# Router in batches of seven tiles, and expert results added to the output by adding scatters

**Profiler page.** One profiled execution on the slowest core, in us unless ns is written; L12 is line 12 of the kernel. 1 busy time (PEld: TensorE's weight loads), 2 busy tenths in 40 slices (PEclk: granted clock), 3 DMA queues, 4 the chain that ended last, 5 costly groups with the idle time before them and its releaser, 6 DMA issues. The chain is left out here.

```text
span 6362.3 us, 104068 instructions
## 1 busy us (share of the span) xinstructions
PE 5048.5 (79%) x25004; PEld 3452.3 (54%) x25014; DVE 3640.2 (57%) x6664; ACT 2640.6 (42%) x6588; POOL 3308.4 (52%) x3737
## 2 busy tenths in 40 slices
PE   0999988887999999999996676767777776519980
PEld 0555555556888888888885343422222224416650
DVE  8883333336888888888884655544444444522224
ACT  0778665555666666666663223200000000102220
POOL 1777555556677777777773011047777773140006
PEclk9999998998999999999998788889999997559995
DMA  6556655556777777777777231247777775053337
GB/s 263 214 211 240 223 199 199 206 194 222 253 255 254 251 254 253 254 253 252 255 250 239 91 130 73 87 139 208 208 208 208 208 208 120 31 191 115 115 113 226
DMA packets 402642, 1252.62 MB, mean 197 GB/s; under 512 B 64477, under 2 KB 78001, under 8 KB 401713
## 3 DMA queue, kind: packets, MB, share of 16 engines
q0 software_dynamic: 219200, 721.66, 34.8%
q1 hardware_dynamic: 120048, 296.28, 12.8%
q10 hardware_dynamic: 63360, 234.32, 11.4%
HBM read 844.25 MB, written 407.76 MB: 197 GB/s over the span
## 5 line engine op out<-in xcount | busy, mean ns | idle before, releaser
L748 POOL DMA_INDIRECT p_got<-table_a,p_words x880 | 908.4, 1032 | 575.4 <-DMA p_words<-rows 255.2
L327 POOL DMA_INDIRECT rows<-p_stage,p_index x784 | 795.2, 1014 | 638.0 <-ACT p_stage L454 425.4
L1381 PE MATMUL p_ps_a<-p_got,p_hot 128*128 128x512 f32 x1760 | 826.8, 614 | 317.9 <-DMA p_got<-table_b,p_index 217.3
L1353 POOL DMA_INDIRECT p_got<-table_b,p_index x880 | 841.3, 956 | 311.7 <-issue 231.3
L776 PEld LDWEIGHTS p_ps_a<-p_hot,p_m 128*128 128x128 f32 x5280 | 728.5, 191 | 233.2 <-issue 0.6
L351 PE MATMUL p_ps_w<-p_wf,p_h 128*128 128x512 f32 x1568 | 832.6, 612 | 0.0
L811 ACT ACTIVATE p_hot<-p_hot,p_words 128x128 f32<-128x128 f32 x2640 | 820.3, 389 | 14.4
L1381 PEld LDWEIGHTS p_ps_a<-p_got,p_hot 128*128 128x128 f32 x1760 | 322.0, 193 | 818.2 <-issue 749.5
L861 DVE SCALAR_TENSOR_TENSOR p_sums<-p_sums,edge_keep,p_ps_a 128x1024 f32 x441 | 564.4, 1280 | 350.6 <-PE p_ps_a L779 350.6
L779 PE MATMUL p_ps_a<-p_hot,p_m 128*128 128x128 f32 x5280 | 733.9, 275 | 0.0
L776 PE MATMUL p_ps_a<-p_hot,p_m 128*128 128x128 f32 x5280 | 731.8, 275 | 0.0
(11 more groups left out here) (293 smaller groups left out, 7500.1 us busy)
## 6 DMA issues: line engine op xcount, KB each, us to landing
p_words<-rows ACTq DMA_DIRECT2D x440, 520.0 KB, 3.7
rows<-p_zeros SPq DMA_DIRECT2D x98, 520.0 KB, 2.6
packed<-p_zeros SPq DMA_DIRECT2D x53, 512.0 KB, 7.6
p5b_rows<-packed SPq DMA_DIRECT2D x106, 256.0 KB, 2.6
results<-p5b_y SPq DMA_DIRECT2D x106, 256.0 KB, 2.0
agg<-p_sums SPq DMA_DIRECT2D x49, 512.0 KB, 4.3
p_agg<-agg SPq DMA_DIRECT2D x49, 512.0 KB, 5.3
p_got<-table_a,p_words POOLq DMA_INDIRECT x880, 4.2
```

Source lines behind the costliest of these rows:

```text
L327: nc.gpsimd.indirect_dma_start(out=io["rows"], out_offset=bass.IndirectOffsetOnAxis(ap=index[:, k, c:c + 1], axis=0), in_=stage[:, k, c, : ...
L748: nc.gpsimd.indirect_dma_start(out=got[:, u, c, :], out_offset=None, in_=io["table_a"], in_offset=bass.IndirectOffsetOnAxis(ap=words[:, u, ...
L1353: nc.gpsimd.indirect_dma_start(out=got[:, k, c, :], out_offset=None, in_=io["table_b"], in_offset=bass.IndirectOffsetOnAxis(ap=index[:, k, ...
L1381: nc.tensor.matmul(ps_a[:, g, :], hot[:, u % 2, c, :], got[:, u, c, :], start=(c % 2 == 0), stop=(c % 2 == 1)).then_inc(spent, 1)
```

**Timings so far.**

| stage | from, to | what is busy |
|---|---|---|
| batches of the router | 5354 to 5503 | PE 16.44 of 20 us, granted clock 0.50 |
| ranking and places, all tokens at once | 5503 to 5541 | VectorE 19.13 of 20 us |
| scatters to `packed` | 5541 to 5666 | GpSimd 15.13 of 20 us, 204 GB/s |
| experts, first transfer to last matmul | 5677 to 6185 | PE 95.88 of 100 us, granted clock 1.00 |
| gathers, weighing and output | 6185 to 6362 | GpSimd 53.51 of 80 us, 224 GB/s |

**Task.**

```python
def _L1_ffn_ref(x, router_w, router_b, W1, b1, W2, b2):   # 8 experts, 2 per token, hidden 256
    logits = xf @ router_w + router_b
    probs = jax.nn.softmax(logits, axis=-1)
    sel_w, sel_idx = jax.lax.top_k(probs, TOP_K)
    sel_w = sel_w / (jnp.sum(sel_w, axis=-1, keepdims=True) + 1e-09)
    comb = comb.at[jnp.arange(n)[:, None], sel_idx].add(sel_w)
    h = jax.nn.gelu(jnp.einsum('nd,edf->nef', xf, W1) + b1[None], approximate=False)
    y = jnp.einsum('nef,efd->ned', h, W2) + b2[None]
    out = jnp.einsum('ne,ned->nd', comb, y)
...
x = x + _L1_ffn_ref(_layernorm(x, axis=-1)[None], ...)[0]
```

**Patch.** The router now works batch by batch: behind the logits of a batch it ranks the experts, counts, and finds the places of that batch, and scatters the batch's rows to a region per expert in a new list `moe`, whose rows also carry the eight weights and the token's number. The counts of a batch are formed on PE after the logits of the next batch. The last tile of a region is read so that it overlaps the one before it, and a 0 weight is used for rows already done; fillers make up the first 128 rows of each region. Meanwhile `acc` is stored to the output. In `expert_tiles` ScalarE multiplies each result by its weights and GpSimd adds it to the output with an adding scatter, each of which waits for the one before it; four row buffers are refilled when the adding scatter of their tile has landed. `combine` and the clearing of `packed` are gone.

The diff, cut to its core:

```diff
...
+MOEW = D + N_EXP + 2
+CAP = NPAD + P
...
-                for n in range(CLEAR):
-                    clear_packed(i * CLEAR + n - CLEAR)
...
+            for i in range(NBATCH):
+                sp.dma_start(io["out"][i * TB * P:(i + 1) * TB * P, :].rearrange("(t p) d -> p t d", p=P),
+                             acc[:, i * TB:(i + 1) * TB, :]).then_inc(x3_out, 16)
+            sp.wait_ge(empty_ok, 1)
+            sp.dma_start(io["moe"][N_EXP * CAP + P:N_EXP * CAP + 2 * P, :], empty[:]).then_inc(filled, 16)
+            sp.wait_ge(filler_ok, 1)
+            for e in range(E):
+                sp.dma_start(io["moe"][e * CAP:e * CAP + P, :], filler[:, e, :]).then_inc(filled, 16)
             sp.wait_ge(x_in, 16 * 2)
+            sp.wait_ge(x3_out, 16 * NBATCH)
+            sp.wait_ge(filled, 16 * (E + 1))
 
...
-            with pool.Fori(0, NBATCH) as i:
+            def scatter(i, s):
+
+                pool.wait_ge(rows_ok, i + 1)
+                pool.sem_inc(passed, 1)
                 for j in range(TB):
-                    scatter(j, i * TB + j + 1)
-            for j in range(TB):
-                pool.wait_ge(scattered[j], 32 * NBATCH)
+                    for k in range(2):
+                        nc.gpsimd.indirect_dma_start(
+                            out=io["moe"], out_offset=bass.IndirectOffsetOnAxis(ap=at[:, s, k, j:j + 1], axis=0),
+                            in_=rows[:, s, j, :], in_offset=None).then_inc(scattered[s], 16)
+
+            for i in range(NBATCH):
+                scatter(i, i % 2)
+            pool.wait_ge(scattered[0], 16 * 2 * TB * ((NBATCH + 1) // 2))
+            pool.wait_ge(scattered[1], 16 * 2 * TB * (NBATCH // 2))
 
...
+            def counts(i):
+
+                pe.wait_ge(picked_ok, i + 1)
+                flat = picked_h[:].rearrange("p t e -> p (t e)")
+                nc.tensor.matmul(ps_c[:, 0, 0:TB * E], tri_h[:], flat, start=True, stop=False, skip_group_check=True)
+                for j in range(TB - 1):
+                    n = TB - 1 - j
+                    nc.tensor.matmul(ps_c[:, 0, (j + 1) * E:TB * E].rearrange("p (t e) -> p t e", e=E), ones_h[:],
+                                     picked_h[:, j:j + 1, :].to_broadcast([P, n, E]), start=False, stop=j == TB - 2,
+                                     skip_group_check=True)
+                for j in range(TB):
+                    mm = nc.tensor.matmul(ps_c[:, 1, 0:E], ones_h[:], picked_h[:, j, :], start=j == 0, stop=j == TB - 1,
+                                          skip_group_check=True)
+                mm.then_inc(summed, 1)
+
...
+            for i in range(NBATCH):
+                t, s = i * TB, i % 2
...
+                if i:
+                    counts(i - 1)
+                if i == 1:
+                    rank_others()
+                if i == 2:
+                    name_fillers()
+            counts(NBATCH - 1)
...
+            def shares(i):
+                act.wait_ge(shifted, i + 1)
+                nc.scalar.activation(prob[:], prob[:], ACT.Exp).then_inc(exp_ok, 1)
+
+            for i in range(NBATCH):
+                act.wait_ge(var_ok, i + 1)
+                nc.scalar.activation(small[:, 4, :], small[:, 0, :], ACT.Sqrt).then_inc(std_ok, 1)
+                if i:
+                    shares(i - 1)
...
+            def choose(i):
+
+                cmp4, cmp24 = (c[:].rearrange("p t (e f) -> p t e f", e=E) for c in (cmp, cmp2))
...
+                link(nc.vector.tensor_tensor(prob[:], prob[:], each(2), ALU.mult))
+                nc.vector.tensor_tensor(cmp24, other, mine_p, ALU.is_gt)
+                link(nc.vector.tensor_tensor(cmp4, other, mine_p, ALU.is_equal))
+                link(nc.vector.tensor_tensor(cmp[:], cmp[:], lower[:].to_broadcast([P, TB, E * E]), ALU.mult))
+                link(nc.vector.tensor_tensor(cmp[:], cmp[:], cmp2[:], ALU.add))
+                link(nc.vector.tensor_reduce(rank[:], cmp4, AX.X, ALU.add))
+                nc.vector.tensor_scalar(picked_h[:], rank[:], 2.0, None, ALU.is_lt).then_inc(picked_ok, 1)
+                if i == 0:
+                    nc.vector.tensor_scalar(other_f[:], rank[:, 0:2, :], 2.0, None, ALU.is_ge)
+                    nc.vector.tensor_scalar(other_h[:], rank[:, 0:2, :], 2.0, None, ALU.is_ge).then_inc(others_ok, 1)
...
+            def send(i):
...
+                link(last)
+                link(nc.vector.tensor_tensor(picked[:], chosen[:, 0], chosen[:, 1], ALU.add))
+                link(nc.vector.tensor_tensor(picked[:], picked[:], prob[:], ALU.mult))
+                link(nc.vector.tensor_reduce(red[:, 1, :], picked[:], AX.X, ALU.add))
+                link(nc.vector.tensor_scalar(red[:, 1, :], red[:, 1, :], 1e-9, None, ALU.add))
+                link(nc.vector.reciprocal(red[:, 3, :], red[:, 1, :]))
+                nc.vector.tensor_tensor(rows[:, s, :, D:D + E], picked[:], each(3), ALU.mult)
+                nc.vector.tensor_copy(rows[:, s, :, D + E].bitcast(U32), token_f[:, i * TB:(i + 1) * TB])
...
+                dve.wait_ge(summed, i + 1)
+                link(nc.vector.tensor_tensor(place[:], ps_c[:, 0, 0:TB * E].rearrange("p (t e) -> p t e", e=E),
+                                             base[:, b:b + 1, :].to_broadcast(over), ALU.add))
+                nc.vector.tensor_tensor(base[:, 1 - b, :], base[:, b, :], ps_c[:, 1, 0:E], ALU.add)
+                for k in range(2):
+                    last = nc.vector.tensor_tensor(valued[:, k], chosen[:, k], place[:], ALU.mult)
+                link(last)
+                link(nc.vector.tensor_reduce(place_f[:], valued[:], AX.X, ALU.add))
+                nc.vector.tensor_copy(at[:, s], place_f[:]).then_inc(rows_ok, 1)
...
+                nc.vector.tensor_copy(filler[:, :, D + E].bitcast(U32), ps_n[:, 1, 0:E]).then_inc(filler_ok, 1)
+
+            measure(0)
+            normalise(0)
+            for i in range(1, NBATCH):
+                measure(i)
+                shift(i - 1)
+                normalise(i)
+                choose(i - 1)
+                send(i - 1)
+                if i == 2:
+                    place_others()
...
             link(nc.vector.tensor_scalar(count_i[:], count_i[:], 7, None, ALU.arith_shift_right))
             link(nc.vector.tensor_copy(tiles, count_i[:]))
-            link(nc.vector.memset(first, 0.0))
-            link(nc.vector.tensor_tensor_scan(first[:, 1:E], tiles[:, 0:E - 1], zero[:, 0:E - 1], 0.0, ALU.add, ALU.add))
-            link(nc.vector.tensor_scalar(start, first, float(P), None, ALU.mult))
-
-            for e in range(E):
-                link(nc.vector.tensor_tensor_scan(until[:, e, :], total[:, e, :], zero[:], start[:, e:e + 1],
-                                                  ALU.add, ALU.add))
-            link(nc.vector.tensor_tensor(until[:], until[:], total[:], ALU.subtract))
-            link(nc.vector.tensor_tensor(until[:], until[:], ps_c[:, 0, 0:E * NB].rearrange("p (e t) -> p e t", e=E),
-                                         ALU.add))
-            for k in range(2):
-                link(nc.vector.tensor_scalar(chosen[:], rank[:], float(k), None, ALU.is_equal))
-                link(nc.vector.tensor_tensor(valued[:], chosen[:], until[:].rearrange("p e t -> p t e"), ALU.mult))
-                link(nc.vector.tensor_reduce(place_f[:, :, k], valued[:], AX.X, ALU.add))
-                link(nc.vector.tensor_tensor(valued[:], chosen[:], prob[:], ALU.mult))
...
+            link(nc.vector.tensor_copy(tile_expert[:], which))
+            link(nc.vector.tensor_tensor(start, start, skip[:], ALU.subtract))
+            link(nc.vector.tensor_copy(tile_row[:], start))
...
+        w2 = shared["acc"][:, 0:2 * N_EXP, :].rearrange("p (e f) d -> p e f d", e=N_EXP)
+        b2 = shared["acc"][:, 2 * N_EXP:3 * N_EXP, :].rearrange("p e d -> p (e d)")
+        rows = m.sb("rows", [P, RB, MOEW])
...
             def load(n, k):
-                sp.dma_start(rows[:, k, :], io["packed"][tile_rows(n), :]).then_inc(rows_in[k], 16)
-
...
-            sp.dma_start(b2[:], io["b2"].to_broadcast([P, N_EXP * D])).then_inc(w_in, 16)
-            for k in range(2):
...
-                    sp.wait_ge(turned, ONE + 2 * i + k + 3)
-                    load(2 * i + k + 4, k)
-                    store(2 * i + k, k)
-            for n in range(NT - 4, NT):
-                store(n, n % 2)
-            for k in range(2):
...
+                if k == 1:
+                    sp.dma_start(w2, io["ew2"]).then_inc(w_in, 16)
+                    sp.dma_start(b2, io["b2"].to_broadcast([P, N_EXP * D])).then_inc(w_in, 16)
+            with sp.Fori(0, (NT - RB - 2) // RB) as i:
+                for k in range(RB):
+                    sp.wait_ge(added, 16 * (RB * i + k) + 16)
+                    load(RB * i + k + RB, k)
...
+        @block.gpsimd
+        def _(pool):
+            def add_rows(n, k, u):
+                pool.wait_ge(weighted, n + 1)
+                if not isinstance(n, int) or n:
```

(313 more changed lines are left out.)

157 lines of the change are left out of this document (37 added, 120 removed).

**After the run.** Change in run time: +2.3%.

After the change the kernel takes 6505.43 us (median of four runs, 6502.74 to 6510.02) against 6359.99 us before (again four runs): 1.0229 times as long, 95% interval 1.0211 to 1.0246. The profiled execution has a span of 6505.8 us (6362.3 before).

| stage | before, us | after, us | difference |
|---|---|---|---|
| up to the router | 5340.8 | 5341.8 | +1 |
| router, to the experts' first load | 5340.8 to 5677.6: 336.8 | 5341.8 to 5644.9: 303.1 | -34 |
| experts, to the last matmul | 5677.6 to 6181.7: 504.0 | 5644.9 to 6488.6: 843.7 | +340 |
| from there to the end | 180.7 | 17.2 | -163 |

A forecast was written before the change was run, and what follows sets the result against it. Three successive blocks in the last 1000 us, each bounded by another engine, were taken as wholly on the path to the end. 6359 - 172 - 75 + 106 = 6218; it said 6225 us, range 6150 to 6325.

The forecast's parts named there:

- gathers, weighing and output go: Kernel's end: the 177 us block goes entirely, only the last tile's adding scatter, about 5 us, is left: minus 172 us.
- scatters and ranking go under the batches of the router: Router: 125 us of scatters that ran alone run under the next batch, ranking moves into batches: about minus 75 us.
- its own terms, 252 for 331 us: Router: 215 us for seven batches with set-up, 8 last ranking, 18 its scatters, 11 to the next block.
- The estimate of 30 us a batch: Router: a batch takes 30 us, not 21.3, with VectorE waiting for counts, plus counting, places and the root's chain.
- the experts grow by 106 us: Experts: a tile takes about 5.55 us instead of 4.55, 106 times 1.0 more: plus 106 us.
- the loop as one of four tiles: Experts: row buffer refill waits for its tile's adding scatter; the loop of four tiles is about 4 us too long.
- The prediction's own 4 us: Experts: weighing, scatter and load need 8.6 us and semaphore delays where 5.5 us are available; loop about 4 us too long.
- The clock: Experts, within the slower case: growth is larger if PE's granted clock falls in the longer waits; no size given.
- The strongest way to a slower kernel: Experts: chained adding scatters at 7.5 us each add 313 us, kernel ends near 6425 us; chance of slower 0.13.
- the chain of adding scatters: Experts: each adding scatter waits for the landing of the one before; reading, adding and writing may take 7.5 us.

**Why the prediction was wrong.**

The forecast was 6225 us, faster; the kernel became slower, 6505 us. The main cause is the order in which the experts' row buffers come free. The four buffers are refilled only when the adding scatter of their tile has landed, and TensorE transposes tile n+2 before it computes the second layer of tile n; so the scatter of one tile, a load, a transpose and a second layer make a loop that carries two tiles, 15.7 us in the trace, and a tile takes 7.8 us where it took 4.55. With eight buffers in place of four and nothing else changed, experts and tail fall from 861 to 647 us and the kernel takes 6321.27 us, 0.9914 times the kernel before (6375.52 us on the chip of that run). That it is the order which ties two tiles together is read from the program and the chain of waits; no run changed the order itself.

- Forecast: gathers, weighing and output go, minus 172 us. That was right in kind and nearly in size. From the last matmul to the end it was 180.7 us and is 17.2, minus 163.
- Forecast: scatters and ranking go under the batches of the router, minus 75 us (its own terms, 252 for 331 us, give 79). It was minus 34. The estimate of 30 us a batch missed a wait: normalising a batch waits for all fourteen scatters out of the same row buffer, and these had only just been started, so some 13 us of waiting came into each of five batches (64.4 us in all), and a batch took 40 us. With the wait made per row, a batch takes 27.6 to 30.9 us and the router falls from 303 to 247 us, about the 252 us of the forecast.
- Forecast: the experts grow by 106 us. This is the step that failed, it was plus 340. The prediction saw that scatter and load bring a buffer back about 4 us too late, and its sizes held (scatter about 5 us, measured 4.8 to land; load 2.6, measured 2.6). But it took the loop as one of four tiles, as there are four buffers, and shared the 4 us among four. The order of TensorE's instructions makes it a loop of two tiles: the delay of tile n+4's load stops the second layer of tile n+2, and its scatter. Followed as a chain, the loop is a second layer, bias, weighing, GpSimd's start, scatter, load and transpose, and its length over two is the time of a tile. The prediction's own 4 us, shared by two tiles, would have given 2.0 us a tile, or 212 us in place of 106 (an estimate from its sizes).
- The clock came on top, which the forecast named as a danger but put at nothing in its sum: 1.95 us of each pair, as behind the wait the transposes take 1.01 us in place of 0.60 and the second layer 3.52 in place of 1.98 (means of 13 pairs). Over 53 pairs that is some 103 us, an estimate from these rows; with the 212 us it makes 315 of the 340. With eight buffers the granted clock is 1.00 again.
- The strongest way to a slower kernel was, in the forecast, the chain of adding scatters, at 7.5 us each. The sign came true, the mechanism not: a scatter followed the one before after 5.4 us, and only every second one waited for it. With the adding left out and four buffers kept, no scatter waited for another and the kernel was still 1.0058 times as long as before the change (6412.53 us). The chain is real but is the next bound: with eight buffers it takes 5.73 us a tile, and leaving the adding out there, too, brings the tile to 4.5 us and the kernel to 6171.84 us.

No run took away only the wait of one adding scatter for the one before, since two tiles can add to the same row of the output. The Trainium skill (DMA: Bandwidth & Descriptors, section Rules for kernel authors) says that an accumulating transfer reads its destination and writes it later with nothing held in between, and that the earlier one's semaphore is to be waited for; no run here shows it.

**To carry to other kernels.**

The number of buffers is not the number of tiles that a refill has time for. Follow the loop through each engine's program order: an instruction for a later tile that stands ahead of the current tile's last step takes away as many tiles of slack as it runs ahead (here two of four). Look at every engine in the loop, as here both TensorE and ScalarE have that order. When the release of a buffer moves to a later point (here from the transpose to the landing of a scatter), count the loop again; and let a buffer be released in the pieces in which it is used.

**What the runs showed of the hardware.**

An adding scatter of 128 rows of 2 KB keeps GpSimd for 1.55 us and lands 4.8 us after its issue, the same scatter without adding 0.97 and 2.7 us. GpSimd began a scatter some 0.9 us after the weighing that it waited for had ended (6004.93 to 6005.81 us). With eight buffers, where loads and scatters moved at a higher rate (DMA share 0.53 in place of 0.38), the step of the adding scatters grew from 5.45 to 5.73 us; behind the last load of that run (6244.63 to 6277.24 us, six steps) it was 5.44 us.

TensorE was busy about as long in two stretches of 200 us, 140 us with four buffers and 151 us with eight, at mean granted clocks of 0.83 and 1.00. In the first it stopped for some 4 us once per two tiles, in the second for 1.3 to 1.6 us in each tile.
